# Swish, ranks, pair weights, expert numbers, combined sums and contexts kept in PSUM in a Macaron MoE layer

## The chip, the cores and the metric

One core of a Trainium2 chip runs the kernel. The metric is the device time of one execution in microseconds, from a launch to its end; the number given for a kernel is the median of several executions.

## The reference

A Macaron layer: half a mixture-of-experts feed-forward, linear attention, half a feed-forward again, with the same feed-forward weights, on 16 x 256 = 4096 tokens of 128 numbers.

```
def _swiglu(h):
    glu = jnp.minimum(h[..., ::2], LIMIT)
    lin = jnp.clip(h[..., 1::2], -LIMIT, LIMIT)
    return glu * jax.nn.sigmoid(ALPHA * glu) * (lin + 1.0)
t = _rmsnorm(x, norm_scale)
g = t @ gate_w.T + gate_b
...
vals, idx = jax.lax.top_k(gf, K)
w = jax.nn.softmax(vals, axis=-1)
combine = jnp.zeros((T, E), dtype=tf.dtype).at[jnp.arange(T)[:, None], idx].add(w)
h1 = jnp.einsum('th,efh->tef', tf, w1) + b1
h = _swiglu(h1)
hw = h * combine[:, :, None]
out = jnp.einsum('tef,ehf->th', hw, w2) + combine @ b2
return x + out.reshape(B, S, H)
...
x = x + 0.5 * _L0_ffn_ref(_layernorm(x, axis=-1), ...)
x = x + _L0_attn_ref(_layernorm(x, axis=-1), ...)
x = x + 0.5 * _L0_ffn_ref(_layernorm(x, axis=-1), ...)
```

There are 32 experts, each token goes to K = 4 of them, and hidden and inner width are 128. The attention has 16 heads of 8 and takes softmaxes of q and k over all 128 numbers, so scores divide by a sum and the product k-transposed times v is formed once per sequence.

## The kernel before

Tokens lie on the 128 partitions: 32 tiles of 128 tokens, in two chunks (c = 0, 1) of 16 tiles. The running sum X (128 x 4096, f32) stays in SBUF for the whole kernel. PSUM has 8 banks of 128 x 512 f32, all of them given to named regions: TP (banks 0, 1), H1 (2 and 3; 4 and 5), HT (6), YP (7) for the experts, and, at other times, LOG, RANK (bank 3), CTX (bank 7) and others. There is no scheduler: each engine has a block of its own, written by hand, and the blocks meet in semaphores that an instruction waits for and an instruction raises at its end. Inside the loops the steps are software-pipelined by hand.

The stages are these.

**Route.** For each chunk and each feed-forward DVE normalises (L700), PE makes logits, DVE takes the four best experts (L715, L719), writes one-hot rows `chosen` by comparing `expert_no` with the indices (L725), and makes a mask. PE counts, in RANK, how many earlier tokens go to each expert; DVE adds each expert's base (L757, into `where`), multiplies it into the one-hot rows (L768, `place`), reduces (L773) and turns the slot into a row number (L778 to L782, which raises rows_ready). L788 makes the expert numbers of the slot tiles and raises route_done. L746 reads the counts.

**Scatter and gather.** GpSimd (POOL) sends each token's row to its four slots, 64 indirect DMAs of 128 rows a chunk (L487), and after the experts fetches the four results of each token into YG, again 64 a chunk (L510). With two chunks and two feed-forwards that is 512 indirect DMAs. POOL's order is written out: scatter(0), scatter(1), gather(0), gather(1) and so for the second feed-forward, and it is paced by functions named keep_to_front, keep_to_experts and keep_to_attention, which make it wait for a semaphore of PE, ACT or DVE before an indirect DMA. YG has room for one chunk, so a gather waits until the chunk before it is combined.

**Bias.** `add_b2(f)` multiplies `chosen` with the pair weights `wtop` (L1025, 128 x 2048, once a chunk), PE transposes that and multiplies it with b2, and DVE adds the product from PSUM to X (L1033). The kernel does this before the experts of the first feed-forward and after those of the second.

**Experts.** 48 steps for each feed-forward, each for four slot tiles of 128 rows. In step k PE transposes four tiles of the loaded rows of group k (L1063, xrow) and the hidden tiles of group k-3 (L1063, hid), multiplies group k-1 with w1 (L1162, into H1) and group k-3 with w2 (L1172). ACT does, in this order, `yrow` for group k-4 (L574), `swish` for k-2 (L578), `hidT` for k-3 (L582) and `xT` for k (L586). DVE does, for group k-1, `glu` (L868, a minimum), `lin` (L873, a clamp) and `hid` (L881, (lin + 1) x swish). In ten steps of each feed-forward DVE also combines a tile, in four adds placed between these (L844).

**Combine.** The other tiles are combined in `combine(ph, first, stop)`, 160 adds at L915: X += YG x weight, four times for each token tile, two tiles side by side, each add waiting for the one before it on its tile. Twenty-four of them stand after each experts loop, 48 more in the middle, 64 at the end, after the last L1033.

**Attention.** For each chunk, eight blocks of 256 tokens: PE, ACT and DVE; DVE's L948 divides the context from PSUM by its sum into `ctxs`, and L955 adds that to X. ACT's exponentials (L617) go into `esm`, which shares swish's SBUF.

A step of ACT's loop waits as this shows (m0, t0, g0 are the counts of earlier feed-forwards):

```
if live(k, 2, NGF):
    act.wait_ge(glu_ready, k + (g0 - 1))
    wait_count(act, hid_ready, k + (g0 - 3))
    a.activation(swish[:, r, :], glu[:, r, :], ACT.Gelu_apprx_sigmoid).then_inc(swish_ready, 1)
if live(k, 3, NGF):
    act.wait_ge(turned, k + (t0 + 1))
    wait_count(act, multiplied, k + (m0 - 2))
    a.activation(hidT[:, s, :], HT, ACT.Copy).then_inc(hidT_ready, 1)
```

`turned` is raised by PE's transposes, `multiplied` by its second product.

## Time and profile before

| what | value |
|---|---|
| median of 3 timed runs | 872.02 us (866.06 to 880.24) |
| the profiled execution, its own time | 878.41 us |
| its span, first to last instruction | 876.7 us |
| mean granted TensorE clock in it | 0.839 |
| instructions | 12778 |
| DMA | 108.13 MB, mean 123 GB/s |

The profiled execution is one run, with its own time of 878.41; 1.7 us of it lie outside the span. A row of a group of instructions gives their busy time, the mean of one in ns, and after the second bar the idle time of their engine just before them with what ended most of it. "remote" and "another core or an unknown queue" stand for a wait that no instruction in the trace ended at that moment; "issue" for time in which the engine waited for nothing that the profile shows. A POOL row of DMA_INDIRECT is the time POOL spends on making that transfer's descriptors, not the transfer.

### The profile page before, as it was taken

How to read it: one execution, taken by the hardware profiler on the slowest of the kernel's cores; microseconds unless marked ns; L12 is line 12 of the kernel's file. 1: busy time of each engine (PE TensorE's matmuls, PEld its weight loads, DVE VectorE, ACT ScalarE, POOL GpSimd, SP SyncE). 2: the span in 40 equal slices, each digit the busy share in tenths (PEclk: the TensorE clock that was granted, in tenths of full speed). 3: DMA queues.
4: the chain of work that ended last, by engine and by line, in shares of the span. 5: the costliest groups of instructions: out<-in, count | busy, mean ns of one | idle time of the engine just before them, and what ended most of it. 6: DMA issues, size and time to landing. Idle time of an engine off the chain costs nothing.

```text
span 876.7 us, 12778 instructions
## 1 busy us (share of the span) xinstructions
PE 546.2 (62%) x3164; PEld 455.9 (52%) x3165; DVE 441.8 (50%) x1248; ACT 351.2 (40%) x752; POOL 516.9 (59%) x537
## 2 busy tenths in 40 slices
PE   4141965888898878467423744688889798851000
PEld 4141354877787767245311534577778687751000
DVE  6943612444455656537765655444545555631045
ACT  4342321555554555446503644254555455420000
POOL 3465556665526565566667667656643565667772
PEclk9999987999999999768555965799999999856555
DMA  7991013455445554211111111345444554413221
GB/s 278 418 362 42 32 34 108 151 166 170 156 146 162 159 157 127 76 42 46 43 42 45 43 48 46 117 155 170 162 164 147 152 171 148 128 57 99 54 54 54
DMA packets 54163, 108.13 MB, mean 123 GB/s; under 512 B 12560, under 2 KB 19952, under 8 KB 53232
## 3 DMA queue, kind: packets, MB, share of 16 engines
q1 hardware_dynamic: 37744, 74.13, 24.8%
q0 software_dynamic: 16384, 33.59, 13.1%
q8 instruction: 15, 0.25, 0.1%
q14 instruction: 20, 0.16, 0.1%
HBM read 51.00 MB, written 56.62 MB: 123 GB/s over the span
## 4 chain that ended last, share of the span: by engine, by line
PE 29%; another core or an unknown queue 24%; DVE 22%; issue 13%; ACT 7%; DMA 2%; POOL 1%; ACTq 0%; DVEq 0%; SPq 0%; POOLq 0%
PE PS L1172 9%; PE PS L1162 9%; PE PS L1063 7%; DVE X L915 5%; ACT hidT L582 2%; DVE glulin L868 2%; DVE topi L719 1%; ACT swish L617 1%; DVE place L1025 1%; DVE st L666 1%; DVE chosen L725 1%; PE PS L1084 1%; DVE pos L773 1%; DVE place L768 1%
## 5 line engine op out<-in xcount | busy, mean ns | idle before, releaser
L510 POOL DMA_INDIRECT YG<-ys,row x256 | 253.4, 990 | 177.2 <-issue 79.2
L487 POOL DMA_INDIRECT xs<-U,row x256 | 256.4, 1002 | 165.6 <-issue 88.7
L1162 PE MATMUL PS<-W,xT 128*128 x768 | 189.2, 391 | 0.0
L868 DVE TENSOR_SCALAR glulin<-PS 128x512 f32<-128x512 f32 x96 | 66.4, 691 | 194.9 <-PE PS L1172 82.9
L1162 PEld LDWEIGHTS PS<-W,xT 128*128 128x128 f32 x768 | 143.2, 197 | 18.2 <-issue 1.4
L1172 PE MATMUL PS<-W,hidT 128*128 x768 | 110.4, 288 | 63.6 <-ACT hidT L582 48.5
L1172 PEld LDWEIGHTS PS<-W,hidT 128*128 128x128 f32 x768 | 100.1, 197 | 85.7 <-issue 83.3
L574 ACT ACTIVATE yrow<-PS 128x512 f32<-128x512 f32 x96 | 57.3, 597 | 168.5 <-remote 76.4
L881 DVE SCALAR_TENSOR_TENSOR hid<-glulin,swish 128x512 f32<-128x512 f32 x96 | 66.8, 696 | 16.5 <-ACT swish L578 9.9
L1063 PE MATMUL PS<-ident,xrow 128*128 128x128 f32 x384 | 61.3, 286 | 15.8 <-DMA xrow<-xs 8.1
L578 ACT ACTIVATE swish<-glulin 128x512 f32<-128x512 f32 x96 | 60.4, 630 | 26.5 <-DVE glulin L868 13.9
L586 ACT ACTIVATE xT<-PS 128x512 f32<-128x512 f32 x96 | 56.6, 590 | 32.1 <-issue 31.8
L873 DVE TENSOR_SCALAR glulin<-PS 128x512 f32<-128x512 f32 x96 | 65.3, 681 | 0.0
L582 ACT ACTIVATE hidT<-PS 128x512 f32<-128x512 f32 x96 | 56.1, 584 | 19.6 <-remote 16.5
L1063 PE MATMUL PS<-ident,hid 128*128 128x128 f32 x384 | 60.7, 283 | 1.5 <-DVE hid L881 1.5
L1063 PEld LDWEIGHTS PS<-ident,xrow 128*128 128x128 f32 x384 | 48.1, 149 | 17.2 <-issue 16.7
L915 DVE SCALAR_TENSOR_TENSOR X<-YG,wtop,X 128x128 f32<-128x128 f32 x160 | 44.5, 344 | 21.5 <-DVE X L915 13.3
L1063 PEld LDWEIGHTS PS<-ident,hid 128*128 128x128 f32 x384 | 47.5, 146 | 1.8 <-DVE hid L881 1.8
L1033 DVE TENSOR_TENSOR X<-X,PS 128x2048 f32<-128x2048 f32 x4 | 9.1, 2286 | 66.2 <-remote 57.1
L1063 PE MATMUL PS<-ident,U 128*128 128x128 f32 x64 | 16.5, 427 | 36.7 <-issue 20.6
L844 DVE SCALAR_TENSOR_TENSOR X<-YG,wtop,X (+1 forms) x96 | 32.7, 341 | 0.1
L1063 PEld LDWEIGHTS PS<-ident,U 128*128 128x128 f32 x64 | 13.4, 242 | 37.2 <-issue 31.6
(167 smaller groups left out, 674.3 us busy)
## 6 DMA issues: line engine op xcount, KB each, us to landing
xrow<-xs SPq DMA_DIRECT2D x96, 256.0 KB
ys<-yrow SPq DMA_DIRECT2D x96, 256.0 KB
xs<-YG SPq DMA_DIRECT2D x6, 2048.0 KB, 14.2
W<-in_w12T SPq DMA_DIRECT2D x1, 6144.0 KB
xs<-U,row POOLq DMA_INDIRECT x256
YG<-ys,row POOLq DMA_INDIRECT x256
out<-X SPq DMA_DIRECT2D x8, 256.0 KB
X<-in_x SPq DMA_DIRECT2D x4, 256.0 KB, 3.7
```

Source lines behind the costliest of these rows:

```text
L487: pool.indirect_dma_start(out=xs[c], out_offset=bass.IndirectOffsetOnAxis(ap=row[:, i:i + 1], axis=0), in_=U[:, (c * CT + t) * H:(c * CT + ...
L510: pool.indirect_dma_start(out=YG[:, t * TOPK + k, :], out_offset=None, in_=ys[c], in_offset=bass.IndirectOffsetOnAxis(ap=row[:, i:i + 1], ...
L574: a.activation(yrow[:, r, :], YP, ACT.Copy).then_inc(yrow_ready, 1)
L578: a.activation(swish[:, r, :], glu[:, r, :], ACT.Gelu_apprx_sigmoid).then_inc(swish_ready, 1)
L582: a.activation(hidT[:, s, :], HT, ACT.Copy).then_inc(hidT_ready, 1)
L868: v.tensor_scalar(glu[:, s, :].rearrange("p (q f) -> p q f", q=GT), h1[:, 0], LIMIT, None, ALU.min).then_inc(glu_ready, 1)
L873: v.tensor_scalar(lin[:, s, :].rearrange("p (q f) -> p q f", q=GT), h1[:, 1], -LIMIT, LIMIT, ALU.max, ALU.min).then_inc(lin_ready, 1)
L881: v.scalar_tensor_tensor(hid[:, s, :], lin[:, s, :], 1.0, swish[:, s, :], ALU.add, ALU.mult)\
L915: v.scalar_tensor_tensor(xt, YG[:, t * TOPK + k, :], wtop[:, w:w + 1], xt, ALU.mult, ALU.add).then_inc(combined, 1)
L1063: last = te.transpose(dst[:, q * P:(q + 1) * P], src[:, q * H:(q + 1) * H], ident[:])
L1162: last = te.matmul(h1, xT[:, s, q * P:(q + 1) * P], W[:, bass.ds(es[q], 2 * H)], start=True, stop=True)
L1172: last = te.matmul(y, hidT[:, s, q * P:(q + 1) * P], W[:, bass.ds(es[q] + 2 * H, H)], start=True, stop=True)
```

## The change

Six tiles that DVE reads or writes beside POOL's indirect DMAs move from SBUF to PSUM, so that an operation that read two SBUF tiles reads one tile there.

- `swish` is no tile any more: ACT writes it over the glu half of H1 in PSUM, and hid reads it there. So it must come after lin is taken from the same bank, and waits for lin_ready. In ACT's order hidT now stands ahead of swish. PE's next product into that bank waits for hid_ready.
- `where` is gone: L757 writes into RANK, and L768 reads RANK. RANK's bank is needed longer, so PE waits for rows_ready at four places where it waited for route_done (before the first ranks of a route, before the first bias stage, before the experts, between the attention's chunks), and the weight shift of the front uses TP's banks in place of 2 and 3.
- `expert_no` is copied into PSUM (EXPERT) once for each route, and `wtop` (WTOP) twice for each bias stage.
- In `combine` the first three sums of a tile go to PSUM (`part`), and the fourth goes from there to X. The adds between the experts' steps (L844) are as before.
- L948 writes the context back into CTX in PSUM, and L955 reads it there.

```
-                    if live(k, 2, NGF):
-                        act.wait_ge(glu_ready, k + (g0 - 1))
-                        wait_count(act, hid_ready, k + (g0 - 3))
-                        a.activation(swish[:, r, :], glu[:, r, :], ACT.Gelu_apprx_sigmoid).then_inc(swish_ready, 1)
                     if live(k, 3, NGF):
...
+                    if live(k, 2, NGF):
+                        act.wait_ge(glu_ready, k + (g0 - 1))
+                        act.wait_ge(lin_ready, k + (g0 - 1))
+                        a.activation(H1[r].rearrange("p (q g f) -> p g q f", q=GT, g=2)[:, 0],
+                                     glu[:, r, :].rearrange("p (q f) -> p q f", q=GT), ACT.Gelu_apprx_sigmoid)\
+                            .then_inc(swish_ready, 1)
...
+                link(v.tensor_copy(EXPERT, expert_no[:]))
...
-                                         expert_no[:].rearrange("p (a o e) -> p a o e", a=1, o=1)
+                                         EXPERT.rearrange("p (a o e) -> p a o e", a=1, o=1)
...
-                    link(v.tensor_tensor(where[:, first * NE:stop * NE].rearrange("p (t e) -> p t e", e=NE),
+                    link(v.tensor_tensor(RANK[:, first * NE:stop * NE].rearrange("p (t e) -> p t e", e=NE),
...
-                                         where[:, first * NE:stop * NE].rearrange("p (t o e) -> p t o e", o=1, e=NE)
+                                         RANK[:, first * NE:stop * NE].rearrange("p (t o e) -> p t o e", o=1, e=NE)
...
-                        v.scalar_tensor_tensor(hid[:, s, :], lin[:, s, :], 1.0, swish[:, s, :], ALU.add, ALU.mult)\
-                            .then_inc(hid_ready, 1)
+                        v.scalar_tensor_tensor(hid[:, s, :].rearrange("p (q f) -> p q f", q=GT),
+                                               lin[:, s, :].rearrange("p (q f) -> p q f", q=GT), 1.0, h1[:, 0],
+                                               ALU.add, ALU.mult).then_inc(hid_ready, 1)
...
+                bank = 6 if c else 0
...
+                    if t0 > first:
+                        dve.wait_ge(combined, PAIRS * ph + TOPK * (t0 - 2))
...
-                            v.scalar_tensor_tensor(xt, YG[:, t * TOPK + k, :], wtop[:, w:w + 1], xt,
-                                                   ALU.mult, ALU.add).then_inc(combined, 1)
+                            v.scalar_tensor_tensor(part if k < TOPK - 1 else xt, YG[:, t * TOPK + k, :], wtop[:, w:w + 1],
+                                                   part if k else xt, ALU.mult, ALU.add).then_inc(combined, 1)
...
+                    link(v.tensor_copy(WTOP[c], wtop[:, c * PAIRS:(c + 1) * PAIRS]))
...
-                                    wtop[:, c * PAIRS:(c + 1) * PAIRS].rearrange("p (t o) -> p t o", o=1)
-                                    .broadcast_to([P, PAIRS, NE]), ALU.mult).then_inc(weighted, 1)
+                                    WTOP[c].rearrange("p (t o) -> p t o", o=1).broadcast_to([P, PAIRS, NE]), ALU.mult)\
+                        .then_inc(weighted, 1)
...
-                        wait_count(pe, route_done, ph)
+                        wait_count(pe, rows_ready, CT * ph)
...
-                        wait_count(pe, glu_ready, k + (g0 - 2))
-                        wait_count(pe, lin_ready, k + (g0 - 2))
+                        wait_count(pe, hid_ready, k + (g0 - 2))
...
-                o = PS[:, 2 + r, :].rearrange("p (e n) -> p e n", e=2)
+                o = TP[r].rearrange("p (e n) -> p e n", e=2)
...
+            pe.wait_ge(rows_ready, CT * NCHUNK)
             add_b2(0)
...
+                pe.wait_ge(rows_ready, CT * (f + 1) * NCHUNK)
...
-                            pe.wait_ge(route_done, NCHUNK + c)
+                            pe.wait_ge(rows_ready, CT * (NCHUNK + c))
```

How the instructions stand on ACT in the experts' loop, before (one turn of a step, from hidT on, with the semaphores that each waits for):

```order
L582 ACTIVATE hidT<-PS 128x512 [waits multiplied,turned]
L586 ACTIVATE xT<-PS 128x512 [waits multiplied,turned]
L574 ACTIVATE yrow<-PS 128x512 [waits multiplied]
L578 ACTIVATE swish<-glulin 128x512 [waits hid_ready,glu_ready]
L582 ACTIVATE hidT<-PS 128x512 [waits multiplied,turned]
```

The same stretch of ACT in the changed kernel, where the row PS<-glulin is swish:

```order
L587 ACTIVATE xT<-PS 128x512 [waits multiplied,turned]
L573 ACTIVATE yrow<-PS 128x512 [waits multiplied]
L577 ACTIVATE hidT<-PS 128x512 [waits multiplied,turned]
L581 ACTIVATE PS<-glulin 128x4x128 [waits lin_ready,glu_ready]
L587 ACTIVATE xT<-PS 128x512 [waits multiplied,turned]
```

HidT has moved ahead of swish, and swish's second wait is now for lin and no longer for an earlier hid.

On DVE, from the last expert step of the second feed-forward to the end of the kernel, before:

```order
L868 TENSOR_SCALAR glulin<-PS 128x512
L873 TENSOR_SCALAR glulin<-PS 128x512
L881 SCALAR_TENSOR_TENSOR hid<-glulin,swish 128x512
L915 SCALAR_TENSOR_TENSOR X<-YG,wtop,X 128x128 x24
L1025 TENSOR_TENSOR place<-chosen,wtop 128x2048 x2
L1033 TENSOR_TENSOR X<-X,PS 128x2048 x2
L915 SCALAR_TENSOR_TENSOR X<-YG,wtop,X 128x128 x64
```

The same stretch of DVE in the changed kernel, with the last pair of tiles before the bias stage and the first pair behind it (each pair has three rows: first sums, middle sums, last sums):

```order
L870 TENSOR_SCALAR glulin<-PS 128x512
L875 TENSOR_SCALAR glulin<-PS 128x512
L883 SCALAR_TENSOR_TENSOR hid<-glulin,PS 128x512
...
L922 SCALAR_TENSOR_TENSOR PS<-YG,wtop,X 128x128 x2
L922 SCALAR_TENSOR_TENSOR PS<-YG,wtop,PS 128x128 x4
L922 SCALAR_TENSOR_TENSOR X<-YG,wtop,PS 128x128 x2
L1031 COPY PS<-wtop 128x64 x2
L1035 TENSOR_TENSOR place<-chosen,PS 128x2048 x2
L1043 TENSOR_TENSOR X<-X,PS 128x2048 x2
L922 SCALAR_TENSOR_TENSOR PS<-YG,wtop,X 128x128 x2
```

The order of the work is the same; two copies stand ahead of the pair-weight multiplies, and of the eight adds of a pair of tiles six write PSUM and six read it.

## Rows read from the trace of the kernel before

**Rows 1.** Page, part 1: engine, busy us, share of the span, instructions.

```profile
PE 546.2 (62%) x3164; PEld 455.9 (52%) x3165; DVE 441.8 (50%) x1248; ACT 351.2 (40%) x752; POOL 516.9 (59%) x537
```

**Rows 2.** Page, part 4: the chain that ended last, by engine.

```profile
PE 29%; another core or an unknown queue 24%; DVE 22%; issue 13%; ACT 7%; DMA 2%; POOL 1%; ACTq 0%; DVEq 0%; SPq 0%; POOLq 0%
```

**Rows 3.** Timeline near the end: start us, us, engine, line, operation, idle before.

```profile
839.84 0.94 POOL L510 DMA_INDIRECT YG<-ys,row  x1 [2.08 <-issue]
...
841.37 2.29 DVE L1033 TENSOR_TENSOR X<-X,PS 128x2048 f32<-128x2048 f32 x1 [47.50 <-remote]
...
843.59 0.94 POOL L510 DMA_INDIRECT YG<-ys,row  x1 [0.30 <-issue]
843.69 5.08 DVE L915 SCALAR_TENSOR_TENSOR X<-YG,wtop,X 128x128 f32<-128x128 f32 x19
...
846.21 3.11 POOL L510 DMA_INDIRECT YG<-ys,row  x1 [0.30 <-issue]
...
849.78 0.35 DVE L915 SCALAR_TENSOR_TENSOR X<-YG,wtop,X 128x128 f32<-128x128 f32 x1 [1.01 <-DVE X L915]
```

**Rows 4.** POOL's two lines: durations ns min/median/max, first and last start us.

```profile
L487 POOL DMA_INDIRECT xs<-U,row x256: 952/958/2571, 31.9 to 648.8; - x128
...
L510 POOL DMA_INDIRECT YG<-ys,row x256: 938/944/3107, 255.9 to 859.6; - x128
```

**Rows 5.** Timeline of the front, DVE and POOL.

```profile
31.72 1.73 DVE L768 TENSOR_TENSOR place<-chosen,where 128x1536 f32<-128x1536 bf16 x1
31.89 2.57 POOL L487 DMA_INDIRECT xs<-U,row  x1 [23.92 <-issue]
```

**Rows 6.** Timeline of the first bias stage, DVE and POOL.

```profile
133.55 2.29 DVE L1033 TENSOR_TENSOR X<-X,PS 128x2048 f32<-128x2048 f32 x1 [1.29 <-PE PS L1247]
134.00 0.96 POOL L487 DMA_INDIRECT xs<-U,row  x1 [0.30 <-issue]
```

**Rows 7.** Page, part 5: busy us, mean ns of one, idle before.

```profile
L510 POOL DMA_INDIRECT YG<-ys,row x256 | 253.4, 990 | 177.2 <-issue 79.2
L487 POOL DMA_INDIRECT xs<-U,row x256 | 256.4, 1002 | 165.6 <-issue 88.7
```

**Rows 8.** Timeline of a late expert step, ACT, DVE and PE.

```profile
174.31 0.60 ACT L574 ACTIVATE yrow<-PS 128x512 f32<-128x512 f32 x1 [2.26 <-PE PS L1172]
...
175.02 0.63 ACT L578 ACTIVATE swish<-glulin 128x512 f32<-128x512 f32 x1
...
175.56 0.58 ACT L582 ACTIVATE hidT<-PS 128x512 f32<-128x512 f32 x1
175.77 0.69 DVE L881 SCALAR_TENSOR_TENSOR hid<-glulin,swish 128x512 f32<-128x512 f32 x1 [0.27 <-ACT swish L578]
...
176.28 1.15 PE L1172 MATMUL PS<-W,hidT 128*128 x8 [0.50 <-ACT hidT L582]
...
177.71 0.60 PE L1063 MATMUL PS<-ident,hid 128*128 128x128 f32 x4
```

**Rows 9.** Waits: engine, line, waited for, us in total, times, longest.

```profile
PE PS L1172 <- ACT hidT L582: 48.5, 32, 3.3
...
ACT hidT L582 <- remote: 16.5, 13, 2.0
```

**Rows 10.** Timeline of an expert step without late updates, DVE and PE.

```profile
239.95 0.69 DVE L881 SCALAR_TENSOR_TENSOR hid<-glulin,swish 128x512 f32<-128x512 f32 x1 [0.19 <-ACT swish L578]
...
242.20 0.49 PE L1063 MATMUL PS<-ident,hid 128*128 128x128 f32 x3
```

**Rows 11.** Page, part 5: DVE with and without PSUM operands.

```profile
L868 DVE TENSOR_SCALAR glulin<-PS 128x512 f32<-128x512 f32 x96 | 66.4, 691 | 194.9 <-PE PS L1172 82.9
...
L881 DVE SCALAR_TENSOR_TENSOR hid<-glulin,swish 128x512 f32<-128x512 f32 x96 | 66.8, 696 | 16.5 <-ACT swish L578 9.9
...
L1033 DVE TENSOR_TENSOR X<-X,PS 128x2048 f32<-128x2048 f32 x4 | 9.1, 2286 | 66.2 <-remote 57.1
```

More of the change, by code:

```diff
@@ L102, in build @@
         glu, lin = glulin[:, 0], glulin[:, 1]
-        swish = sb("swish", [P, 2, GW])
         hid = sb("hid", [P, 2, GW])
@@ L166, in build @@
         base = sb("base", [P, NE])
-        where = sb("where", [P, CT * NE])
         pos = sb("pos", [P, PAIRS], I32)
@@ L180, in build @@
         nmax = sb("nmax", [P, 2, 4])
-        esm = swish[:].rearrange("p s (a h) -> p s a h", a=4)
+        esm = sb("esm", [P, 2, 4, H])
         ssum = sb("ssum", [P, 2, 4])
@@ L188, in build @@
         drec = sb("drec", [P, 2, NHEAD])
-        ctxs = sb("ctxs", [P, 2, H])
         PS = ctx.enter_context(nc.psum_tensor("PS", [P, 8, 512], F32))
@@ L202, in build @@
         EID = PS[0:1, 4, 64:64 + ST]
+        EXPERT = PS[:, 7, 384:384 + NE]
+        WTOP = [PS[:, 5, 256 + c * PAIRS:256 + (c + 1) * PAIRS] for c in range(NCHUNK)]
         KV = PS[:, 6, 0:H + 2]
@@ L632, in shifted_w1 @@
                 act.wait_ge(shift_done, k + 1)
-                a.activation(w1_pair(k), PS[:, 2 + r, :].rearrange("p (e n) -> p e n", e=2), ACT.Copy).then_inc(w_ready, 1)
+                a.activation(w1_pair(k), TP[r].rearrange("p (e n) -> p e n", e=2), ACT.Copy).then_inc(w_ready, 1)
             sweep(act, 0, NE // 2, 0, shifted_w1)
@@ L913, in combine @@
                             xt = X[:, (c * CT + t) * H:(c * CT + t + 1) * H]
+                            part = PS[:, bank, t % GT * H:(t % GT + 1) * H]
                             w = c * PAIRS + t * TOPK + k
-                            v.scalar_tensor_tensor(xt, YG[:, t * TOPK + k, :], wtop[:, w:w + 1], xt,
-                                                   ALU.mult, ALU.add).then_inc(combined, 1)
+                            v.scalar_tensor_tensor(part if k < TOPK - 1 else xt, YG[:, t * TOPK + k, :], wtop[:, w:w + 1],
+                                                   part if k else xt, ALU.mult, ALU.add).then_inc(combined, 1)
                     if ph < NCHUNK:
@@ L947, in step @@
                         dve.wait_ge(drec_ready, k + (n0 - 2))
-                        v.tensor_tensor(ctxs[:].rearrange("p a (h d) -> p a h d", d=HD),
+                        v.tensor_tensor(CTX[:, :, 0:H].rearrange("p a (h d) -> p a h d", d=HD),
                                         CTX[:, :, 0:H].rearrange("p a (h d) -> p a h d", d=HD),
@@ L954, in step @@
                         xt = X[:, bass.ds((k - 3) * (2 * H) + c * CT * H, 2 * H)]
-                        v.tensor_tensor(xt, xt, ctxs[:].rearrange("p a n -> p (a n)"), ALU.add).then_inc(attn_done, 1)
+                        xt = xt.rearrange("p (a n) -> p a n", a=2)
+                        v.tensor_tensor(xt, xt, CTX[:, :, 0:H], ALU.add).then_inc(attn_done, 1)
                     else:
@@ L1022, in add_b2 @@
                 for c in range(NCHUNK):
+                    link(v.tensor_copy(WTOP[c], wtop[:, c * PAIRS:(c + 1) * PAIRS]))
+                for c in range(NCHUNK):
                     if c:
@@ L1231, in _ @@
             last.then_inc(fold_done, 1)
-            pe.wait_ge(route_done, NCHUNK)
             def add_b2(f):
```

## The prediction

> **What bounds the kernel now.** I read the busy shares first. No engine is full: PE has 62% of the span and POOL 59% [rows 1]. So neither is a bound by itself, and the chain of waits decides. It gives PE 29%, DVE 22%, and 24%, the second largest part, to "another core or an unknown queue" [rows 2]. There is only one core. The pieces of that share are waits for semaphores whose sender had long been done, and they lie where POOL issues indirect DMAs back to back. I read it so: while POOL issues without a pause, updates from PE and from DVE itself reach their waiters late. The end of the kernel shows it best. The second bias add waited 47.50 us for "remote" and started at 841.37, behind a pause of POOL of 2.08 us; then 19 combine adds ran in 5.08 us, 0.27 us each; a few microseconds on, one add of 0.35 us waited 1.01 us for the add before it on its own engine [rows 3]. So the kernel has two speeds, and what POOL does sets which.
>
> Next I looked at POOL's instructions themselves. A scatter's median is 0.958 us and its longest 2.571; a gather's are 0.944 and 3.107 [rows 4]. The timeline says when the long ones come. One of 2.57 us lies beside DVE's 1.73 us placing multiply, which reads two tiles of SBUF; one of 3.11 us lies inside the burst of adds, which read YG and X from SBUF [rows 3, 5]. Beside the 2.29 us bias add, whose second operand is in PSUM, a scatter takes 0.96 us, its ordinary time [rows 6]. So it is two SBUF inputs that hold POOL, and the change aims at that.
>
> A rule of the Trainium skill speaks against this reading: "SBUF — State Buffer", section "Who interferes with whom", says that a tensor_tensor with two SBUF inputs takes only the read interface that VectorE shares with GpSimd, while descriptor generation wants the write interface, so such an operation would not delay it. By that rule POOL keeps its times. The trace disagrees, as the 2.57 beside the placing multiply shows [rows 5]; the rule is a rival below.
>
> **What the held time is worth.** The mean of a scatter is 1002 ns, of a gather 990 [rows 7]. Less the medians that is (1002 - 958) x 256 = 11.3 us and (990 - 944) x 256 = 11.8 us, 23 us in all, and no more can come back on POOL. Between the experts' steps and in the middle of the kernel POOL waits for its pacing or has room, so most of it is hidden. Three places remain. In the front the DMA at 31.89 loses 2.57 - 0.96 = 1.6 us, POOL's whole run and the pause after it move forward, and about half of another such hold is recovered in the weight stage: 2.4. In the middle, 1.2 (taken between 0 and two holds of that size, 3.2). At the end, gather(3) follows holds beside the last combine of the experts and the two pair-weight multiplies, each like that of the front: up to 3 x 1.6 = 4.8. Its pause, and with it the second bias add, would come earlier. But the 2.2 us in which POOL was held at 846.21 (3.11 - 0.94) also kept the adds at their fast speed, and that goes; I count half of the 4.8, 2.4. Sum of these: 6.0 us, bounds 0 and 23.
>
> **ScalarE's new order.** In the expert loop ScalarE did yrow, swish, hidT, xT, and now does yrow, hidT, swish, xT. PE's second product waits for hidT. One late step shows the chain: yrow at 174.31, swish 175.02, hidT 175.56, the product 176.28 [rows 8]. With hidT directly behind yrow (0.54 us after it, the pitch of swish to hidT), it starts at 174.85 and the product at 175.57, 0.71 earlier. What is late next is hid: swish now waits for lin too and comes behind hidT, at about 175.6 rather than 175.02, so hid moves from 175.77 to 176.35 and ends at 177.04; the transposes of hid, at 177.71 before, can start at 177.1. So 0.6 of the 0.71 stays. The waits view counts 32 such waits of PE for hidT; in 13 cases hidT itself waited for a late update, and there nothing is won [rows 9]. (32 - 13) x 0.6 = 11.4, say 12 with the few tenths that some of the thirteen give. Bounds: 0, and 32 x 0.71 = 23. In a step without a late update, swish and hid are about 0.6 us later; there hid started at 239.95 with 0.69 of work and its transposes at 242.20, so 1.56 us of slack hides it [rows 10]. If the cover were gone it would cost 0.6 us in a step; the cover is thinnest in the 20 steps in which DVE also carries four combine adds, 20 x 0.6 = 12 us, which would just undo the gain. Swish's output in PSUM has no row: the nearest are swish itself, SBUF to SBUF at 0.63 us, and hidT, PSUM to SBUF at 0.58 [rows 8]; I take 0 more, between -0.1 and +0.1 us a time, hidden as above or worth 32 x 0.1 = 3 us at either end. PE's first product waits for hid in place of glu and lin; PE has already waited for a later hid than that in its own order, so nothing is queued behind a new wait.
>
> **DVE's operands in PSUM.** A PSUM source costs nothing visible: clamps from PSUM take 691 ns, hid from SBUF alone 696; the bias add, PSUM and SBUF, 2286 for four times the columns [rows 11]. So the 96 hid operations, 160 combine adds, placing and rank sums keep their durations; 0, with bounds of -0.01 and +0.01 us each, 3 us over all of them if none were hidden. The Trainium skill, "VectorE: DVE Perf Modes", in its section on the TRN2 errata, gives PSUM sources 62 cycles more, which would be an estimated 65 ns a time and some 4 us on the path; the trace disagrees, since the clamp from PSUM is no dearer (691 against 696).
>
> New are copies to PSUM. From 512 and 2048 columns (696 and 2286 ns) a column costs 1.035 ns and the fixed part 166 ns, so 64 columns cost 0.23 us. Two stand before each of the two bias stages, on the path: 4 x 0.23 = 0.9 us. The four of 32 columns (0.2 each) stand where DVE waits for logits and are hidden; uncovered they cost 0.8. PE's waits for rows_ready, where it waited for route_done, come before ranks, the first bias stage, experts and the second attention half. Queued behind them is all of PE's next stage, and behind that ScalarE and DVE. Rows come after the placing multiply and a reduction, which ran while PE was still on earlier work, so I take 0.4 us, between 0 and the 1.73 of the multiply [rows 5].
>
> **Sum** against the profiled execution: 878.4 - 6.0 - 12 + 0.9 + 0.4 = 861.7, a gain of 16.7. That execution lies 6.4 above the median of the timed runs, 872.0, whose own spread is 866 to 880; the predicted median is 872.0 - 16.7 = 855.3, taken as 855.
>
> **Rivals.**
> The gain is hidden. Late updates have many causes; if a step freed early only waits for the next late update, ScalarE's order and POOL's few microseconds change little. For it: 13 of 32 hidT already wait so, and the pauses of POOL, paced by other waits, stay where they were. Against it: the chain charges the product and the transposes directly. It leaves about 4 us of gain: 868.
>
> Starved adds, the slower side. The bursts that now hold POOL also keep POOL from starving them. Afterwards POOL issues on beside a burst of 24 adds, after each experts loop, and each add waits for its predecessor as that of 849.78 did: 1.36 us a piece for 0.27, 1.1 us more. With all 48 adds of the two bursts that is +53 us. It eats the gain from 15 adds on and makes the kernel slower by over 2% from 31 on; I price 40 of 48, +44 - 16.7 = +27, at 899. For it: the slow adds begin at 849.78, right after POOL was let go [rows 3]. Against: the first 2.5 us of that burst, from 843.69 to 846.21, ran fast although POOL was issuing at its ordinary 0.94 [rows 3], and one add in four, the first of each tile, still reads two SBUF tiles and holds POOL.
>
> POOL is the true driver. All 23 us of held time come through, since each pause ends some late wait: 872.0 - 23 - 12 + 1.3 = 838. For it: 24% of the chain hangs on such waits. Against: much of POOL's idle time is pacing.
>
> The operands do not matter to POOL. Then only ScalarE's order counts: 872.0 - 12 + 1.3 = 861. The Trainium skill's rule on the read interface, named above, would give this. Against it stands the pair of multiply and bias add [rows 5, 6].
>
> **How the numbers follow.** The forecast gets 0.42, the hidden gain 0.24, starved adds 0.18, POOL as driver 0.12, operands without effect 0.04. The forecast's own range, with half of what its two large terms (6 and 12) leave to their bounds on either side, is 841 to 864. A measurement of this kernel can tell about 2% from no change, 17.4 us: below 854.6 is faster. A little more than half of the forecast's chance lies there, 0.22; POOL as driver gives 0.12, and the other two gains 0.06: faster 0.40. Slower, over 889, is the starved case with 0.02 for a loss of hid's cover on top of a hidden gain, 0.20. The same: 0.40. Eight in ten lie between 836 and 884: the low end is POOL as driver, the high end takes in a third of the starved adds with no other gain.
>
> **What would show it.** Right: no POOL instruction over 1.3 us beside placing, pair weights or the later adds of a combine, with means near 0.95; waits of PE for hidT cut from 48.5 us by a fourth; hid later by 0.6 and its transposes not waiting on it. Wrong: adds of a combine 1.4 us apart after an experts loop; a new wait of PE for hid or rows; POOL's long ones still there; or the same total of "remote" waits with each merely moved.

## The result and the profile after

The changed kernel is slower: 883.99 us median of 10 executions (879.25 to 891.14) against 873.85 of the kernel before on the same chip (10 executions, 866.06 to 887.46), 10.1 us more; ratio 1.0149, interval 1.0099 to 1.0199. The forecast was 855 with a range of 836 to 884, and faster: the sign is wrong. Its profiled execution took 878.92 us, one of the shortest, with a span of 877.2. That this is hardly more than the 876.7 of the profile before is due to the front, up to the start of the first yrow: 144.2 us here, 155.4 there. That is chance: it is 152.2 and 156.9 in two more profiles of the changed kernel, 147.3 and 155.6 in two more of the kernel before.

The ratio leaves out executions far above a kernel's fastest, and where the kernel before scatters it misleads (before against itself read 1.0156 on one chip), so the experiments below are compared by medians over all executions, beside the kernel before on the same chip, and the ratio is given where it says something else.

First, what the change was to do to POOL and to DVE's own times. Page, part 5, of the changed kernel (busy us, mean ns, idle before):

```profile
L509 POOL DMA_INDIRECT YG<-ys,row x256 | 243.0, 949 | 180.0 <-issue 77.1
L486 POOL DMA_INDIRECT xs<-U,row x256 | 246.3, 962 | 170.1 <-issue 97.5
...
L870 DVE TENSOR_SCALAR glulin<-PS 128x512 f32<-128x512 f32 x96 | 66.0, 688 | 113.3 <-remote 73.0
L883 DVE SCALAR_TENSOR_TENSOR hid<-glulin,PS 128x512 f32<-128x512 f32 x96 | 66.0, 688 | 106.3 <-ACT PS L581 77.0
...
L1043 DVE TENSOR_TENSOR X<-X,PS 128x2048 f32<-128x2048 f32 x4 | 9.2, 2288 | 88.9 <-remote 79.2
```

and the shortest, median and longest indirect DMA of POOL's two lines:

```profile
L486 POOL DMA_INDIRECT xs<-U,row x256: 955/962/1132, 31.7 to 640.5; - x128
...
L509 POOL DMA_INDIRECT YG<-ys,row x256: 940/947/1084, 245.7 to 846.5; - x128
```

Against [rows 4, 7, 11]: no indirect DMA takes over 1.13 us where the longest took 2.57 and 3.11, and the means fell from 1002 and 990 to 962 and 949 ns. That is (1002 - 962 + 990 - 949) x 256 = 20.7 us of POOL's time, of the 23 that I had counted. The hid operation with a PSUM input takes 688 ns (696), the bias add 2288 (2286): the operand costs nothing. The timeline of the front, against [rows 5]:

```profile
31.53 1.73 DVE L770 TENSOR_TENSOR place<-chosen,PS 128x1536 f32<-128x1536 bf16 x1
31.69 1.13 POOL L486 DMA_INDIRECT xs<-U,row  x1 [23.71 <-issue]
```

The placing multiply is the same 1.73 us, and the DMA beside it 1.13. So each operation did what the change says, and the time still grew. Busy shares and the chain of waits, to be read against [rows 1, 2]:

```profile
PE 558.6 (64%) x3164; PEld 451.1 (51%) x3165; DVE 438.5 (50%) x1256; ACT 349.5 (40%) x752; POOL 496.4 (57%) x537
...
another core or an unknown queue 9%; DVE 3%; PE 1%; DMA 0%; issue 0%; ACT 0%; DVEq 0%; ACTq 0%
```

The chain's shares add up to 13% only: it can't be followed back beyond the last stage of the kernel. 9% of the span, 79 us, is "another core or an unknown queue", and the waits view names the two that make it:

```profile
DVE X L1043 <- remote: 79.2, 2, 40.1
...
DVE hid L883 <- ACT PS L581: 77.0, 73, 3.3
...
PE PS L1181 <- ACT hidT L577: 31.6, 32, 2.1
...
ACT hidT L577 <- remote: 25.6, 13, 3.0
```

The two late bias adds waited 79.2 us (57.1 before). The rows under it belong to the experts, and are read further down. Here is the last stage, from the last yrow on:

```profile
762.47 0.60 ACT L573 ACTIVATE yrow<-PS 128x512 f32<-128x512 f32 x1 [2.25 <-PE PS L1181]
...
765.48 2.29 DVE L1035 TENSOR_TENSOR place<-chosen,PS 128x2048 f32<-128x2048 bf16 x1
765.85 0.95 POOL L509 DMA_INDIRECT YG<-ys,row  x1 [4.70 <-issue]
...
775.75 3.74 PE L1254 MATMUL PS<-b_s,glulin 128*128 128x128 f32 x32
...
781.00 0.27 PE L1254 MATMUL PS<-b_s,xT 128*128 128x128 f32 x1 [0.52 <-issue]
...
801.39 0.37 PE L1254 MATMUL PS<-b_s,hidT 128*128 128x128 f32 x1 [2.43 <-issue]
...
804.19 0.37 PE L1254 MATMUL PS<-b_s,hidT 128*128 128x128 f32 x1 [2.43 <-issue]
...
814.01 2.29 DVE L1043 TENSOR_TENSOR X<-X,PS 128x2048 f32<-128x2048 f32 x1 [40.13 <-remote]
...
815.39 0.37 PE L1254 MATMUL PS<-b_s,hidT 128*128 128x128 f32 x1 [2.43 <-issue]
...
828.97 0.95 POOL L509 DMA_INDIRECT YG<-ys,row  x1 [2.12 <-issue]
...
855.42 2.29 DVE L1043 TENSOR_TENSOR X<-X,PS 128x2048 f32<-128x2048 f32 x1 [39.12 <-remote]
857.74 0.36 DVE L922 SCALAR_TENSOR_TENSOR PS<-YG,wtop,X 128x128 f32<-128x128 f32 x1
```

and the rows of the kernel before that answer to the first, to the products and to the first bias add (the second is in [rows 3]):

```profile
770.73 0.60 ACT L574 ACTIVATE yrow<-PS 128x512 f32<-128x512 f32 x1 [2.25 <-PE PS L1172]
...
790.90 1.95 PE L1247 MATMUL PS<-b_s,hidT 128*128 128x128 f32 x16
791.58 2.29 DVE L1033 TENSOR_TENSOR X<-X,PS 128x2048 f32<-128x2048 f32 x1 [9.56 <-remote]
```

Before, PE did the sixteen products with hidT in one go of 1.95 us, 20 us after the last yrow. Now POOL's run starts with the first multiply and nothing holds it. POOL has issued twelve DMAs when PE's products begin to come apart, at 781.00, and from 798.59 on PE makes one product in 2.8 us, though the copies by ScalarE that they need were done by 778.66. The last starts at 815.39.

Both bias adds come late, and the slow products are only a part of it. The first add needs the products that ended at 779.49; it starts at 814.01, 34.5 us behind them (before 2.3 us). The second starts at 855.42, 39.7 us behind the last product (before 48.5). POOL's pause ended at 828.97 and the second add did not come with it; it came 8 us after POOL's last DMA had ended, and the 64 adds of the last combine stand behind it, 17 us that before lay partly beside POOL. From the end of the last yrow to the end of the span it is 877.2 - 763.07 = 114.1 us, before 876.7 - 771.33 = 105.4. I call this the last stage below.

### The profile page after: what moved, and what is told of

It reads as the page before. It is cut to its first block and busy times, and to the rows that moved or that the text cites. A ratio compares the mean times of both kernels' runs of the same rounds, so it can differ in the third digit from the quotient of the medians.

```text
span 877.2 us, 12792 instructions
## 1 busy us (share of the span) xinstructions
PE 558.6 (64%) x3164; PEld 451.1 (51%) x3165; DVE 438.5 (50%) x1256; ACT 349.5 (40%) x752; POOL 496.4 (57%) x537
## 5 line engine op out<-in xcount | busy, mean ns | idle before, releaser
L509 POOL DMA_INDIRECT YG<-ys,row x256 | 243.0, 949 | 180.0 <-issue 77.1
L486 POOL DMA_INDIRECT xs<-U,row x256 | 246.3, 962 | 170.1 <-issue 97.5
L1171 PE MATMUL PS<-W,xT 128*128 x768 | 192.1, 394 | 5.0 <-issue 4.0
L1171 PEld LDWEIGHTS PS<-W,xT 128*128 128x128 f32 x768 | 142.0, 195 | 32.7 <-issue 16.5
L1181 PE MATMUL PS<-W,hidT 128*128 x768 | 107.1, 283 | 41.3 <-ACT hidT L577 31.6
L1181 PEld LDWEIGHTS PS<-W,hidT 128*128 128x128 f32 x768 | 97.5, 193 | 62.3 <-issue 59.8
L883 DVE SCALAR_TENSOR_TENSOR hid<-glulin,PS 128x512 f32<-128x512 f32 x96 | 66.0, 688 | 106.3 <-ACT PS L581 77.0
L577 ACT ACTIVATE hidT<-PS 128x512 f32<-128x512 f32 x96 | 57.1, 595 | 63.6 <-PE PS L1073 28.1
L581 ACT ACTIVATE PS<-glulin 128x512 f32<-128x512 f32 x96 | 57.5, 599 | 14.0 <-DVE glulin L875 12.2
L1043 DVE TENSOR_TENSOR X<-X,PS 128x2048 f32<-128x2048 f32 x4 | 9.2, 2288 | 88.9 <-remote 79.2
L1073 PEld LDWEIGHTS PS<-ident,hid 128*128 128x128 f32 x384 | 44.3, 143 | 15.3 <-DVE hid L883 8.1
L1073 PE MATMUL PS<-ident,U 128*128 128x128 f32 x64 | 16.5, 427 | 36.5 <-issue 15.3
L1198 PE MATMUL PS<-qkvW,hidT 128*128 128x384 f32 x64 | 29.9, 552 | 0.0
```

Of the source, the lines that this page charges most:

```text
L486: pool.indirect_dma_start(out=xs[c], out_offset=bass.IndirectOffsetOnAxis(ap=row[:, i:i + 1], axis=0), in_=U[:, (c * CT + t) * H:(c * CT + ...
L509: pool.indirect_dma_start(out=YG[:, t * TOPK + k, :], out_offset=None, in_=ys[c], in_offset=bass.IndirectOffsetOnAxis(ap=row[:, i:i + 1], ...
L581: a.activation(H1[r].rearrange("p (q g f) -> p g q f", q=GT, g=2)[:, 0], glu[:, r, :].rearrange("p (q f) -> p q f", q=GT), ACT.Gelu_apprx_ ...
L883: v.scalar_tensor_tensor(hid[:, s, :].rearrange("p (q f) -> p q f", q=GT), lin[:, s, :].rearrange("p (q f) -> p q f", q=GT), 1.0, h1[:, 0] ...
L1073: last = te.transpose(dst[:, q * P:(q + 1) * P], src[:, q * H:(q + 1) * H], ident[:])
L1171: last = te.matmul(h1, xT[:, s, q * P:(q + 1) * P], W[:, bass.ds(es[q], 2 * H)], start=True, stop=True)
```

## The experiments

Each group of runs was on one chip. "Loops" is both experts loops together, each from its first yrow's start to its last one's end, in us; like the last stage it comes from one profiled execution.

| run | median, us | before there | difference | last stage | loops |
|---|---|---|---|---|---|
| swish_only | 889.43 | 891.94 | -2.5 | 108.3 | 411.9 |
| combine_only | 886.99 | 891.94 | -5.0 | 109.5 | 411.9 |
| places_only | 896.67 | 891.94 | +4.7 | 114.5 | 407.5 |
| after_pause | 885.80 | 891.94 | -6.1 | 103.4 | 410.0 |
| before_again | 876.42 | 874.97 | +1.4 | 104.5 | 401.6 |
| after_again | 886.13 | 874.97 | +11.2 | 114.9 | 405.6 |
| wtop_only | 881.47 | 874.97 | +6.5 | 115.9 | 405.6 |
| after_no_wtop | 875.73 | 874.97 | +0.8 | 106.6 | 406.7 |
| after_hold | 897.80 | 893.38 | +4.4 | 110.7 | 407.7 |
| after_paced | 877.26 | 893.38 | -16.1 | 94.5 | 411.0 |
| before_paced | 885.31 | 893.38 | -8.1 | 97.9 | 411.0 |
| order_only | 887.06 | 893.38 | -6.3 | 107.0 | 405.6 |
| after_third | 897.54 | 893.63 | +3.9 | 114.4 | 408.5 |
| after_hold2 | 895.63 | 893.63 | +2.0 | 108.9 | 411.0 |
| after_copies | 892.22 | 893.63 | -1.4 | 107.3 | 408.8 |
| order_combine_paced | 878.06 | 893.63 | -15.6 | 98.8 | 404.7 |
| before_third | 877.90 | 877.96 | -0.1 | 106.3 | 406.8 |
| order_only2 | 872.92 | 877.96 | -5.0 | 105.9 | 398.9 |

The two controls, the kernel before as a run of its own, read +1.4 (4 executions) and -0.1 (12): differences under 2 us say nothing. The executions of the kernel before spread over 16 to 29 us on one chip, widest (858 to 887) on the one of wtop_only, so that a single difference of 5 or 6 us, from few executions, is weak.

One thing sorts the profiles: whether the pair-weight multiplies of the last stage read only one SBUF tile, with no wait of POOL in place of the hold. In the five where that is so (the changed kernel, after_again, after_third, places_only, wtop_only) the first bias add starts 34 to 69 us behind the products that it needs, the second 92.4 to 93.9 us behind the end of the last yrow, later than POOL's last DMA, and the last stage takes 114.1 to 115.9 us. In the nine where the multiplies hold POOL and it has no new wait (the three of before, swish_only, combine_only, after_no_wtop, after_copies, order_only, order_only2) the first add starts 1.0 to 2.8 us behind its products, the second 64.5 to 85.2 us behind the last yrow, while POOL is still issuing, and the last stage takes 104.5 to 109.5 us.

**The parts alone.** In the first group the change is taken apart: swish with ACT's order; the sums of combine; everything else.

```
swish_only:   - swish = sb("swish", [P, 2, GW])      + ACT writes H1[r], hid reads h1[:, 0], hidT ahead of swish
combine_only: + part = PS[:, bank, t % GT * H:(t % GT + 1) * H]
places_only:  + RANK, EXPERT, WTOP and CTX in place of where, expert_no, wtop and ctxs
```

> The kernel before with swish in PSUM, hidT ahead of swish and hid reading PSUM, and nothing else of the change. Theory 1 (POOL's uninterrupted run beside the last bias stage loses the time, the experts are neutral): 872 to 877, within 0.5% of before, both experts loops within 3 us of the 203.6 and 200.6 us that they took before. Theory 2 (the later hid makes the experts slower): 880 to 890, the loops 5 us or more longer each. My prediction's term: 12 us faster.

> The kernel before with only the partial sums of combine in PSUM. Theory 1: 872 to 880, since the multiplies of the bias stage still hold POOL at the start of its last run. Theory 3 (adds that no longer hold POOL are starved): 884 or more, with adds 1.4 us apart in the bursts after the experts loops.

> The kernel before with ranks, expert numbers, pair weights and contexts in PSUM, but swish and combine as before. Theory 1: the front gains up to 10 us as in the changed kernel, and the last bias stage loses 15 to 20, since the two pair-weight multiplies no longer hold POOL: 878 to 886, first bias add of the last stage 20 us or more later behind the experts' end than before. Theories 2 and 3: 865 to 873.

This chip is slower than the one of the expectations, 891.94 for the kernel before, so the differences count and not the times. Swish alone: -2.5, no loss in time, and no gain that is clear of none (ratio 0.9978, 0.9945 to 1.0011), though its loops were the longest of all at 411.9 (combine_only has the loop's code of before and 411.9 on that chip too). Combine alone: -5.0 (ratio 0.9969, 0.9928 to 1.0011); its adds run at 0.27 us, so theory 3 falls. The places lose 4.7 (ratio 1.0062, 1.0027 to 1.0097) with the last stage at 114.5, and their first bias add came 76 us after the last yrow. Theory 1 keeps the place; the front's 10 us did not come back here.

**Is it POOL's run?** The first test was a pause:

```
+ if ph == NPHASE - 1 and t == 2:
+     pool.wait_ge(b2_added, 2 * NCHUNK)
```

> The changed kernel, with POOL waiting after the eighth of its last 64 gathers until both bias adds of the last stage are done. Theory 1: the bias stage runs without late updates in about 24 us, the combine adds then follow POOL's gathers instead of standing behind the end of them: 866 to 875, 10 us or more under the changed kernel, though POOL ends 10 us later. Theories 2 and 3: POOL's last run bounds the end, so the pause costs what it takes, 890 to 900.

-6.1 against before on that chip, last stage 103.4, though POOL's last DMA ended 96.9 us behind the last yrow, in the changed kernel 84.4. The expected 10 us against the changed kernel can't be told, since that did not run on this chip. But the end isn't set by POOL's amount of work alone: when POOL rests counts.

**Which edit.** The pair weights alone, and the changed kernel without them:

```
wtop_only, against before:
+ link(v.tensor_copy(WTOP[c], wtop[:, c * PAIRS:(c + 1) * PAIRS]))
- wtop[:, c * PAIRS:(c + 1) * PAIRS].rearrange("p (t o) -> p t o", o=1)
+ WTOP[c].rearrange("p (t o) -> p t o", o=1).broadcast_to([P, PAIRS, NE]), ALU.mult)
```

> The kernel before itself, as control and for a profile on the same chip as the other runs: ratio 1.000 within 0.004. Its last stage, from the end of the last yrow to the end of the span, takes 103 to 108 us, as the 105.4 of its first profile.

> The changed kernel itself, beside its variants. Theory 1 (time is lost in the last bias stage): ratio 1.010 to 1.020 as measured first, the last stage 112 us or more, the front no faster than before by more than 3 us, since the 10 us that its first profile gained there were chance. Theory 4 (several small losses, none dominant): the same ratio, but a last stage within 3 us of before and the loss spread over experts and middle.

> The kernel before with only the pair weights copied to PSUM and read there. Theory 1: the two multiplies of the last bias stage no longer hold POOL, PE and DVE are slowed earlier in it, ratio 1.005 to 1.015, last stage 112 us or more. Theory 4: ratio 0.998 to 1.003, last stage as before. My prediction's term: 2 us faster.

> The changed kernel with the pair weights in SBUF again, so that the bias multiplies read two SBUF tiles. Theory 1: ratio 0.995 to 1.004, the last stage back to 103 to 109 us. Theory 4: ratio 1.008 or more.

By medians and last stages all four came out as theory 1 had them: +6.5 with this one edit, and of the +11.2 of the whole change +0.8 is left without it. By the ratio they did not: the control read 1.0156 (1.0022 to 1.0290) for an expected 1.000, wtop_only 1.0174 (1.0100 to 1.0249), after_again 1.0229 (1.0152 to 1.0306), after_no_wtop 1.0120 (1.0072 to 1.0167). So the +6.5 rests on a scattered kernel before; firmer is that after_again stands 10.4 us over after_no_wtop, with intervals that overlap little. The profiled execution of wtop_only was its longest (888.50) and that of before_again its shortest (869.68), so their last stages are better read with the fourteen above than as a pair. The timeline of wtop_only from its last yrow on,

```profile
770.31 0.60 ACT L576 ACTIVATE yrow<-PS 128x512 f32<-128x512 f32 x1 [1.42 <-PE PS L1176]
...
855.60 0.37 PE L1251 MATMUL PS<-b_s,hidT 128*128 128x128 f32 x1 [2.43 <-issue]
...
858.40 0.37 PE L1251 MATMUL PS<-b_s,hidT 128*128 128x128 f32 x1 [2.43 <-issue]
...
862.61 2.29 DVE L1037 TENSOR_TENSOR X<-X,PS 128x2048 f32<-128x2048 f32 x1 [77.72 <-remote]
```

has the same sign, products 2.8 us apart until a little after POOL's last DMA; both bias adds come in one go at 862.61. Without the edit (after_no_wtop)

```profile
771.89 0.60 ACT L573 ACTIVATE yrow<-PS 128x512 f32<-128x512 f32 x1 [2.25 <-PE PS L1179]
...
791.26 1.95 PE L1252 MATMUL PS<-b_s,hidT 128*128 128x128 f32 x16
...
845.94 2.29 DVE L1041 TENSOR_TENSOR X<-X,PS 128x2048 f32<-128x2048 f32 x1 [51.68 <-remote]
```

the sixteen products take 1.95 us, 19 us behind the last yrow, as in the kernel before, and the second add comes 73 us behind it, in the changed kernel 92. The first profile of the changed kernel had also a front 10 us faster (first bias add at 119.27, where the first profile of before has 129.97); so has before_again (119.76), so that was chance.

**The hold, or the copies and the reading?** POOL's waits imitate the two holds:

```
+ if i == 0 or i == 4:
+     pool.wait_ge(weighted, NCHUNK + 1 + i // 4)
```

> The changed kernel; POOL waits before the first and the fifth of its last 64 gathers until the first and the second pair-weight multiply are done, about the 1.7 and 1.1 us for which these held it before. Theory 1 (the hold itself was what the last bias stage lived on): its last stage, from the last yrow to the end, falls from 114 to 104 to 109 us, the time 7 to 11 us under the changed kernel. Theory 5 (the copies and the reading from PSUM cost it, whatever POOL does): 113 to 117 us and no change from the changed kernel.

> The changed kernel, as the measure for the next two on one chip: 8 to 12 us over before, last stage 113 to 116 us.

> The changed kernel with POOL waiting for the two multiplies before its first and fifth last gather, once more beside the changed kernel. Theory 1 (the hold): 5 us or more under after_third, last stage 104 to 111 us. Theory 5 (copies and PSUM): within 3 us of after_third.

> The changed kernel, where the copies of the pair weights are made but the multiplies read SBUF, and so hold POOL. Theory 1: 6 us or more under after_third, last stage 104 to 109 us. Theory 5, if the copies cost: within 3 us of after_third; if the reading costs, as theory 1.

after_copies differs from the changed kernel only in the operand (`wtop` for `WTOP[c]` in the multiply). It is 5.3 us under after_third, a little less than expected (ratios 1.0017, 0.9983 to 1.0052, and 1.0054, 1.0024 to 1.0084), and its last stage is 107.3: the copies cost nothing that can be seen, and this one operand makes the loss on that chip. It can't tell the hold from the reading; POOL's waits can. after_hold2, which copies and reads PSUM as the changed kernel does, but rests, has in its last stage

```profile
777.58 0.60 ACT L580 ACTIVATE yrow<-PS 128x512 f32<-128x512 f32 x1 [1.80 <-PE PS L1188]
...
798.04 1.95 PE L1261 MATMUL PS<-b_s,hidT 128*128 128x128 f32 x16
...
861.03 2.29 DVE L1050 TENSOR_TENSOR X<-X,PS 128x2048 f32<-128x2048 f32 x1 [60.22 <-remote]
```

the products in one go again and 108.9 us, as theory 1 expects; but the median of the time is only 1.9 us under after_third, where 5 were expected, and the ratios (1.0037 and 1.0054) don't part the two. after_hold missed too: expected 7 to 11 us under the changed kernel, it stands 4.4 us over before (ratio 1.0054, 1.0016 to 1.0093), no better than the changed kernel's +3.9 in the next group. So a rest at that place gives PE its pace back although the multiplies read PSUM, shown twice (last stage 110.7 and 108.9 against 114.4); but that it gives back the time is not shown. The two profiles are of executions that took 889.56 and 888.87 us, 8.2 and 6.8 under the medians of their kernels, so what the longer ones did stays open. In both, the second bias add still waited over 60 us (63.68 and 60.22).

**More rest than before had.** Six waits spread over POOL's first sixteen last gathers:

```
+ if i == 3 or i == 8:
+     pool.wait_ge(b2_turned, NCHUNK + 1 + (i == 8))
+ elif i == 5:
+     pool.wait_ge(b2_copied, 2 * NCHUNK + 2)
+ elif i == 11:
+     pool.wait_ge(b2_done, NCHUNK + 1)
+ elif i == 13 or i == 15:
+     pool.wait_ge(b2_added, NCHUNK + (i - 11) // 2)
```

> The changed kernel; POOL's last gathers number 3, 5, 8, 11, 13 and 15 each wait for an event of the bias stage (transposes, copies, products, adds), so that some 15 gathers lie inside it in place of 8 with the pause. Theory 1: the bias stage runs in about 24 us and POOL ends some 7 us earlier than with the pause: last stage 95 to 100 us, ratio 0.980 to 0.990. Theory 5: 105 us or more.

> The same waits of POOL in the kernel before. Theory 1: nearly the same as in the changed kernel, last stage 96 to 102 us, ratio 0.980 to 0.992, since what counts is when POOL rests and not which operand lies where. Theory 5: better than the changed kernel with these waits by 8 us or more.

-16.1 and -8.1 us. In after_paced the bias stage is over 25 us behind the last yrow, with POOL's sixteenth gather issued right after the second add:

```profile
784.84 0.60 ACT L586 ACTIVATE yrow<-PS 128x512 f32<-128x512 f32 x1 [2.24 <-PE PS L1194]
...
806.02 1.95 PE L1267 MATMUL PS<-b_s,hidT 128*128 128x128 f32 x16
...
808.01 2.29 DVE L1056 TENSOR_TENSOR X<-X,PS 128x2048 f32<-128x2048 f32 x1 [0.66 <-issue]
...
810.57 0.94 POOL L522 DMA_INDIRECT YG<-ys,row  x1 [0.58 <-DVE X L1056]
```

The rest of the adds then follow the gathers. Its ratio is 0.9817 (0.9768 to 0.9865), the best of all kernels here. Theory 1 expected both kernels nearly alike, and the changed one is 8 us better: with POOL's rests given by waits, its other edits are worth something. order_combine_paced, before with ACT's order, PSUM sums and the same waits, shows that most of that can be had without the pair weights.

> The kernel before with hidT ahead of swish (alone 6.9 us faster), with the sums of combine in PSUM (alone 4.5 us faster) and with POOL's waits on the last bias stage (alone 9 us faster). If these add up: 18 to 21 us faster, ratio 0.975 to 0.982. If the ground they gain is the same: 9 to 12 us, 0.986 to 0.990.

-15.6 us lies between the two expectations, and the ratio (0.9875, 0.9831 to 0.9920) within the second's: the gains add up in part at most.

**ACT's order.**

```
  a.activation(yrow[:, r, :], YP, ACT.Copy).then_inc(yrow_ready, 1)
+ if live(k, 3, NGF): hidT
  if live(k, 2, NGF): swish
- if live(k, 3, NGF): hidT
```

> The kernel before with hidT ahead of swish in ScalarE's order and nothing else. My prediction's term: 12 us faster, ratio 0.983 to 0.990. Theory 6 (a step freed early only waits for the next late update, and POOL is paced by the steps): 0.997 to 1.003, PE's waits for hidT cut, but the two experts loops together within 3 us of before.

> hidT ahead of swish and nothing else, once more. If the gain of 6.9 us is real: ratio 0.989 to 0.996, loops together 4 us or more under those of before_third. Theory 6 (freed steps only wait for the next late update): 0.997 to 1.003, loops within 3 us.

> The kernel before itself, for its profile on the chip of the other run. If this chip gives about 892 us: theory 1 expects its second last bias add to come later than before (60 us or more behind PE's product, where it was 48.5) and a last stage of 108 to 111 us, so that less is left to lose; the experts loops together 408 to 412 us. If it gives about 874 us: last stage 103 to 107 us, loops 401 to 405.

-6.3 and -5.0 us, on two chips (ratios 0.9926, 0.9888 to 0.9964, and 0.9927, 0.9857 to 0.9998): the order does gain, about half of the 12 us that I gave it, and theory 6, by which nothing is won, falls. In the second pair the loops are 7.9 us shorter, though the profiled execution of order_only2 (869.15) is one of its shorter ones and that of before_third (882.51) one of its longest; the 406.8 of before_third is also over the 401 to 405 expected. The waits of order_only2

```profile
DVE hid L881 <- ACT swish L582: 50.8, 54, 3.3
...
ACT hidT L578 <- remote: 42.1, 21, 3.1
...
PE PS L1172 <- ACT hidT L578: 40.9, 38, 4.1
```

against those of before_third on the same chip

```profile
PE PS L1172 <- ACT hidT L582: 58.9, 33, 8.3
...
ACT hidT L582 <- remote: 12.3, 10, 1.6
```

suggest where the other half went: PE waits 18 us less for hidT, but hidT itself waits 42.1 us for late updates, where it waited 12.3. before_third came on a chip that gave 878, so what the chips with 892 do with their longer time stays open.

## Why the prediction was wrong

- **What bounds the kernel.** That late updates beside POOL's runs bound it was right, but I read them too narrowly, as late semaphores. PE's products that wait for nothing were slowed too, so beside POOL's run engines that only issue lose their pace too.
- **The end of the kernel, the step that failed.** The term was 2.4 us of gain: the two pair-weight multiplies hold POOL, so without the holds "its pause, and with it the second bias add, would come earlier". The pause did end 2.6 us earlier, 65.9 us behind the end of the last yrow where it was 68.5, but the add came 22.4 us later, at 92.4 where it was 70.0. That the pause brings the add was read from one execution: in the other two of before the add starts 64.5 us behind the last yrow, ahead of the pause, and 72.8 us, 4 us behind it. What the runs showed in place of the gain: the holds fell into the bias stage, and without them its updates come late and PE's products come apart. The last stage is then 7.8 to 11.4 us longer (114.1, 114.9 and 115.9 for wtop_only, against 105.4, 104.5 and 106.3 in the three profiles of before). This one operand brings the loss (wtop_only) and its undoing takes it away (after_no_wtop, after_copies). That it does so through the hold is shown for PE's pace and the length of the stage; for the time, waits of POOL in the holds' place have not shown it.
- **The rival with the right cause had the wrong place.** Starved adds were priced at the 24 adds behind each experts loop, and these run at 0.27 us in the changed kernel too. The same cause struck the stage before the last combine, where I had looked only at the DMAs' lengths. The time of 884 lay 15 us under that rival's. That it lies just inside 836 to 884 is luck: this end of the range stood for a third of the adds starved, and none was.
- **ScalarE's order, mis-sized.** 12 us was the term; alone it measured 5.0 and 6.3, and the whole swish edit 2.5. I had taken each freed hidT as a shorter step, but in the changed kernel hidT waits 25.6 us for late updates (16.5 before), and hid waits 77.0 us for swish (9.9). Most of this second wait is covered, as expected: PE's transposes of hid wait 5.2 us for it (1.5 before). One late step of the changed kernel, against [rows 8]:

```profile
162.00 0.60 ACT L573 ACTIVATE yrow<-PS 128x512 f32<-128x512 f32 x1 [0.67 <-PE PS L1181]
...
164.93 0.60 ACT L577 ACTIVATE hidT<-PS 128x512 f32<-128x512 f32 x1 [2.33 <-remote]
...
165.43 0.59 ACT L581 ACTIVATE PS<-glulin 128x512 f32<-128x512 f32 x1
165.67 0.97 PEld L1181 LDWEIGHTS PS<-W,hidT 128*128 128x128 f32 x8 [1.38 <-issue]
...
166.14 0.69 DVE L883 SCALAR_TENSOR_TENSOR hid<-glulin,PS 128x512 f32<-128x512 f32 x1 [2.94 <-ACT PS L581]
```

  hidT stands ready behind yrow and waits 2.33 us for "remote": the freed time went into the next late update. That the PSUM input of hid takes back a part (2.5 against 5.0 and 6.3, on different chips) is possible, but no pair of runs on one chip tells it.
- **The front and the middle**, 2.4 and 1.2: smaller than what profiles of the kernel before differ by (10 us in the front, 2.7 in the middle), so neither right nor wrong.
- **POOL's held time** (20.7 of 23 us came back), **PSUM operands at no cost** and **the copies** at 0.23 us (two took 0.49) were right, and so were the signs: no indirect DMA over 1.13 us, no starved add, PE's waits for hidT down from 48.5 to 31.6 us. They were true and decided nothing.
- **A rule of the Trainium skill** ("SBUF — State Buffer", section "Who interferes with whom") says that a VectorE instruction with at most one SBUF input, outside the two-port modes, does not contend with GpSimd. The trace agrees: 1.13 us was the longest in 512.

The loss was 10.1 and 11.2 us on two chips and 3.9 on a third, where the kernel before takes 893. Why it is smaller there is open, and no profile of the kernel before was taken on such a chip.

## What to carry to other kernels

An engine that is held may be the reason why the others get on: before freeing it, look which waits end in its pauses, and what else will be running when the pauses are gone. Here the better way was to place the rests by hand, with a few waits where another engine's chain is short and urgent: against the kernel before, 8 us with these waits alone and 16 with them on the changed kernel. And one profile of a kernel whose executions differ by 10 us in one stage can't tell a term of 2 us, nor whether an add that stands behind a pause was brought by it.

## What was not expected of the hardware

- While POOL issued indirect DMAs back to back, PE's products, whose input was ready, started 2.8 us apart, where they take 0.12 us each otherwise (1.95 us for sixteen). With six waits of POOL in the same stage they ran at full pace. By what way POOL's run slows PE, no run here tells.
- DVE started on an update of PE 61 us after PE's product had ended (798.04 + 1.95 to 861.03 in after_hold2). That is three quarters of POOL's last run, and a pause of 2.2 us in it did not bring the add.
- After a real pause POOL issued 34 (after_paced) and 41 (after_pause) DMAs in a row, and DVE's adds beside them went on at 0.27 us each. So it isn't the length of the run alone. What else it takes was not settled.
